# Five 8 KB buffers in place of four in a two-layer triangular convolution: upper loads, reloads of x and output stages

## The chip, the cores and the metric

The kernel runs on the 8 cores of one Trainium2 chip. Every core works on its own two channels and no core waits for another. The time is device microseconds of the slowest core, the median of several runs.

## The reference, cut to what matters

There are 16 channels of 2048 by 2048. Two layers follow each other, and each adds to x a depthwise convolution of the normalised x. The image is masked to its lower triangle ahead of the convolution, and the result is masked again, so above the diagonal the output is x itself. The normalisation takes its mean and variance over a group of two channels, the upper triangle included.

```python
def layer(x, weight):                                # weight (16, 6, 11)
    g = x.reshape(1, 8, 2, 2048, 2048)               # 8 groups of 2 channels
    m, s = g.mean((2, 3, 4)), g.var((2, 3, 4))
    n = ((g - m) / sqrt(s + 1e-5)).reshape(x.shape)
    y = depthwise_conv(where(lower, n, 0), weight, pad=5)
    return x + where(lower, y, 0)

x = layer(x, L0_conv_weight)
x = layer(x, L1_conv_weight)
```

## The kernel before, in words

**Tiling.** A core holds one group, so two channels. The lower triangle of a channel is cut into 16 chunks q = 0 to 15 of 128 columns, and a chunk is kept as patches of 8 rows by 16 columns, one patch position to a partition. Chunk 0 has 2,048 words in a partition, and each later one has 128 less. All chunks of both channels stay in the on-chip array `store`. The strict upper triangle of a channel is cut into 8 flat pieces of 1 MB, so there are 16 upper pieces. They are read only for the statistics, and they go to the output by a copy from DRAM to DRAM.

**Buffers.** `big_all` (line 315) is a row of `NBIG` = 4 buffers of `BIG_WORDS` = 2,064 words (8 KB) in each partition. It has three uses, one after the other:

- In the first stage upper piece n is loaded into buffer n mod `NBIG` (`load_up`, lines 560 to 567). The load waits until piece n − `NBIG` has been counted. Twelve of the pieces are counted by VectorE with batch-norm statistics (line 856). Pieces 5, 7, 9 and 11 are summed by ScalarE (`sum_up`, line 705), since `UPS_SUMMED` names them.
- In the second stage buffers 0 and 1 hold chunk 0 of the two channels in split form. Buffers 2 and 3 are a ring of `XS_SPACE` = 2 × `BIG_WORDS` words for 22 reloads of x (`load_xs`, lines 577 to 583). `ring_places` (lines 260 to 269) lays the reloads one behind the other and goes back to the start when one doesn't fit. `XS_AFTER[k]` is the latest earlier reload whose place reload k overwrites; reload k waits until VectorE has mixed that one in. Reloads 0 to 9 overwrite none.
- In the third stage the outputs of layer 1 go round `NOUT` = `NBIG` − 2 + 1 = 3 stages: `edges_flat`, buffer 2 and buffer 3 (`out_at`, line 435). Step s may write its stage when the store of step s − `NOUT` has landed (line 792 on ScalarE, line 1086 on VectorE).

**First stage.** SyncE issues all loads in one order, `FIRST`: chunks of the lower triangle with upper pieces between them, and pieces 9 to 15 at the end. ScalarE shifts each chunk, GpSimd masks its diagonal, VectorE counts it. TensorE meanwhile convolves the chunks 5 to 15 of layer 0 without the normalisation ("early", 22 of them), since the scale can be put in later. Early units 0 to 18 run ahead of the statistics, and the last three after them. VectorE counts in the fixed order `COUNT_ORDER`; after piece 13 it aggregates what it has (lines 865 to 881), then counts pieces 14 and 15. The sum of these statistics over the partitions is a matmul of TensorE (line 1299), which all the rest waits for.

**Second stage.** Chunks 0 to 4 and an extra strip are convolved in 12 steps. After each step VectorE mends the diagonal (lines 1007, 1010), ScalarE writes the high half of the result and then its sum of squares (lines 769 and 739), and VectorE writes the low half (line 1016), which frees the step's PSUM banks. TensorE works one step ahead, so step s + 2 waits for line 1016 of step s. Between these the 22 early chunks are scaled (line 1021), corrected on GpSimd (lines 645 to 650), and x is added back from its reload (line 1027, a "mix"). The order of VectorE, ScalarE and GpSimd is the string `PLAN0`, written out by hand. SyncE issues the reloads in order; ahead of the first reload with `XS_AFTER` ≥ 0 it issues four upper copies from DRAM to DRAM, and after that one ahead of every odd k, until eight are out (lines 590 to 595).

**Third stage.** 32 steps of layer 1. The ten steps with q under 5 are plain convolutions (line 1130); for the others TensorE works on differences of neighbouring rows (line 1266) in one or two parts. ScalarE takes the first result out of PSUM (line 798), VectorE adds the other two (lines 1093, 1094) and in the gaps prepares the later chunks (lines 1101, 1103, 1075 to 1077). GpSimd adds a correction, then SyncE stores the stage (line 599) and issues one of the other eight upper copies, beginning with step 1.

Of the kernel before, what the change touches and what calls it, by code (L numbers as in the profile page):

```python
# [18 lines left out]
CPG = C // CORES  # L19
# [33 lines left out]
UP_PIECES = 8  # L53
UP_WORDS = (W - 1) * H // 2 // (UP_PIECES * P)
NUP = CPG * UP_PIECES
NBIG = 4
NOUT = NBIG - CPG + 1
UP_LAST = 2
UPS_AFTER_LOWS = 8
# [8 lines left out]
def nc_of(q):  # L68
    return NI - IPC * q
# [8 lines left out]
BIG_WORDS = TPC * (PAD + NI)  # L78
# [181 lines left out]
def ring_places(sizes, space):  # L260

    at, after, p = [], [], 0
    for k, n in enumerate(sizes):
        if p + n > space:
            p = 0
        at.append(p)
        after.append(max([j for j in range(k) if at[j] < p + n and p < at[j] + sizes[j]], default=-1))
        p += n
    return at, after


XS_SPACE = 2 * BIG_WORDS
XS_RING, XS_AFTER = ring_places([TPC * nc_of(q) for _, q in FORMS], XS_SPACE)


# [27 lines left out]
def conv_kernel(nc, xl, xu, xs, w_bands, cst, cst16, out_l, out_u):  # L303
    nc.disable_value_cache = True
    ctx = ExitStack()
    with ctx:
        def sb(name, shape, dt):
            return ctx.enter_context(nc.sbuf_tensor(name, shape, dt))

        def sem(name):  # L310
            return ctx.enter_context(nc.semaphore(name))

        store = [sb(f"store{ch}", [P, STORE_WORDS], F32) for ch in range(CPG)]
        tile_m1 = [sb(f"tile_m1_{ch}", [P, T1_WORDS], F32) for ch in range(CPG)]
        big_all = sb("big", [P, NBIG * BIG_WORDS + 2 * TPC], F32)
        big = [big_all[:, k * BIG_WORDS:(k + 1) * BIG_WORDS] for k in range(NBIG)]
        bands = sb("bands", [P, 2, CPG, 2, 2, P], F32)
# [174 lines left out]
        s_low = [sem(f"low_loaded{n}") for n in range(len(LOWS))]  # L492
        s_up = [sem(f"up_loaded{k}") for k in range(NBIG)]
        s_shift = sem("shift_ready")
# [56 lines left out]
        def _(sp):  # L551
# [8 lines left out]
            def load_up(n):  # L560
                if n >= NBIG:
                    if n - NBIG in UPS_SUMMED:
                        sp.wait_ge(s_up_sum, 2 * (UPS_SUMMED.index(n - NBIG) + 1))
                    else:
                        sp.wait_ge(s_bn, BN_UPTO[UP, n - NBIG])
                ch, k = divmod(n, UP_PIECES)
                sp.dma_start(big[n % NBIG][:, 0:UP_WORDS], xu[ch][k]).then_inc(s_up[n % NBIG], 16)
# [887 lines left out]
```

## Time and profile before

| | us |
|---|---|
| median of 3 runs | 412.74 (412.61 to 414.59) |
| span of the profiled execution, slowest core (core 6) | 413.4 |
| spans of the eight cores in it | 406.9 to 413.4 |
| TensorE busy on core 6 | 382.6 (93%) |
| VectorE busy | 282.7 (68%) |
| ScalarE busy | 210.1 (51%) |

The page gives no time of the profiled execution besides its span, so the span stands for it; it is 0.66 us above the median of the runs. PE is TensorE, DVE VectorE, ACT ScalarE, POOL GpSimd and SP SyncE, whose entries are all issues of DMAs. A row "X <- Y" says that X waited until Y ended. In a timeline the bracket at the end of a row is the idle time of that engine just before it, and what ended it.

### The profile page before, as it was taken

Reading aid. Unit: us, or ns where it says so; the run is one execution under the profiler, and the core shown is the slowest. Engines: PE = TensorE matmul, PEld = TensorE weight load, DVE = VectorE, ACT = ScalarE, POOL = GpSimd, SP = SyncE. Lnnn points to the kernel's source line nnn. Section 1 sums busy time; section 2 is a strip of 40 time slices with the busy share of each in tenths; the row PEclk is TensorE's granted clock in tenths of the full one; section 3 lists DMA queues with packets and bytes.
Section 4 is the critical chain, followed back from the end, with each engine's and each line's share of the span. In section 5 each row is a group of like instructions: output and inputs, shape, how many; then the busy total and the mean of one; then the engine's idle time right before and its main releaser. Section 6 shows DMA issues by size and latency. Waiting matters only on the chain.

```text
span 413.4 us, 6257 instructions; the slowest of 8 cores (406.9 to 413.4 us)
## 1 busy us (share of the span) xinstructions
PE 382.6 (93%) x2332; PEld 247.6 (60%) x2332; DVE 282.7 (68%) x612; ACT 210.1 (51%) x268; POOL 66.2 (16%) x182
## 2 busy tenths in 40 slices
PE   4999999999946999999996998999999988899994
PEld 1895758777623655565553554555566655675683
DVE  2176787637697999989875438244999987863443
ACT  2341945976812577887565751214546634432222
POOL 1220411102000036211311002121000100010123
PEclk8788999999995999999999899999999998999998
DMA  8999999999745992643796000469999997333332
GB/s 215 304 332 309 328 327 338 335 329 329 257 142 122 227 177 73 202 113 107 209 205 223 0 2 1 157 142 203 205 203 194 204 224 243 135 122 147 140 136 96
DMA packets 15806, 80.16 MB, mean 194 GB/s; under 512 B 1952, under 2 KB 4384, under 8 KB 15008
## 3 DMA queue, kind: packets, MB, share of 16 engines
q1 hardware_dynamic: 15776, 79.77, 68.2%
q8 instruction: 18, 0.29, 0.3%
q14 instruction: 12, 0.10, 0.1%
HBM read 61.94 MB, written 34.59 MB: 234 GB/s over the span
## 4 chain that ended last, share of the span: by engine, by line
PE 51%; DMA 20%; DVE 17%; issue 5%; ACT 4%; POOL 1%; SPq 1%; POOLq 0%; DVEq 0%; ACTq 0%
PE psum L1130 33%; PE psum L1266 13%; DMA big<-xu 8%; DMA big<-xs 5%; DMA out_l<-big 5%; DVE store L1101 3%; PE psum L1317 2%; PE psum L1192 2%; DVE bn L856 2%; DMA store<-xl 1%; PE psum L1287 1%; DVE big L1103 1%; DVE big L996 1%; ACT junk L705 1%; DVE big L1087 1%
## 5 line engine op out<-in xcount | busy, mean ns | idle before, releaser
L1130 PE MATMUL psum<-store,wparts 128*128 128x376 f16 (+21 forms) x804 | 132.2, 323 | 3.2 <-DVE store L1016 3.2
L1130 PE MATMUL psum<-store,bands 128*128 128x384 f32 (+23 forms) x384 | 119.2, 460 | 4.7 <-POOL store L625 4.7
L1130 PEld LDWEIGHTS psum<-store,wparts 128*128 128x128 f16 x804 | 76.9, 97 | 55.6 <-issue 5.5
L1130 PEld LDWEIGHTS psum<-store,bands 128*128 128x128 f32 x384 | 72.8, 203 | 38.6 <-issue 14.6
L1266 PE MATMUL psum<-store,wparts 128*128 128x336 f16 (+26 forms) x618 | 62.6, 254 | 6.7 <-DVE big L1094 4.7
L1266 PEld LDWEIGHTS psum<-store,wparts 128*128 128x128 f16 x618 | 42.7, 97 | 22.0 <-issue 7.6
L856 DVE BATCH_NORM_STATS2 bn<-store 128x6 f32<-128x512 f32 (+4 forms) x88 | 43.4, 562 | 17.1 <-POOL store L625 17.1
L798 ACT ACTIVATE big<-psum,sc 128x352 f32<-128x352 f32 (+14 forms) x25 | 18.1, 726 | 62.3 <-PE psum L1266 30.9
L856 DVE BATCH_NORM_STATS2 bn<-big 128x6 f32<-128x512 f32 (+1 forms) x48 | 29.5, 679 | 24.5 <-DMA big<-xu 24.5
L718 ACT ACTIVATE store<-store,sc 128x128 f32<-128x128 f32 (+15 forms) x32 | 36.9, 1193 | 10.9 <-DMA store<-xl 10.9
L697 ACT ACTIVATE store<-psum 128x128 f32<-128x128 f32 (+10 forms) x22 | 17.6, 804 | 40.0 <-PE psum L1130 33.6
L1130 PE MATMUL psum<-big,wparts 128*128 128x504 f16 (+5 forms) x162 | 33.3, 351 | 0.2 <-DVE store L996 0.2
L798 ACT ACTIVATE edges<-psum,sc 128x320 f32<-128x320 f32 (+10 forms) x13 | 9.7, 745 | 34.4 <-PE psum L1130 15.5
L1027 DVE SCALAR_TENSOR_TENSOR store<-store,big 128x128 f32<-128x128 f32 (+10 forms) x22 | 20.8, 963 | 8.3 <-DMA big<-xs 6.6
L1101 DVE SCALAR_TENSOR_TENSOR store<-store,sc 128x704 f16<-128x704 f32 (+10 forms) x44 | 25.1, 611 | 2.1 <-ACT store L805 2.1
L625 POOL TENSOR_TENSOR store<-store,cst 128x128 f32<-128x128 f32 x32 | 13.5, 423 | 77.8 <-ACT store L718 77.7
L739 ACT ACTIVATE junk<-store,sc 128x128 bf16<-128x128 f32 (+10 forms) x22 | 20.5, 932 | 9.7 <-DVE store L1027 8.2
L1093 DVE SCALAR_TENSOR_TENSOR big<-psum,sc,big 128x352 f32<-128x352 f32 (+9 forms) x19 | 10.2, 539 | 20.9 <-ACT big L798 20.9
L1130 PEld LDWEIGHTS psum<-big,wparts 128*128 128x128 f16 x162 | 15.6, 97 | 14.8 <-DVE store L996 0.5
L1016 DVE SCALAR_TENSOR_TENSOR store<-psum,sc,store 128x1920 f16<-128x1920 f32 (+3 forms) x8 | 16.1, 2014 | 8.5 <-ACT junk L739 8.5
L805 ACT ACTIVATE store<-store,sc 128x1408 f16<-128x1408 f32 (+10 forms) x22 | 21.7, 987 | 0.0
L739 ACT ACTIVATE junk<-psum,sc 128x256 bf16<-128x256 f32 (+5 forms) x12 | 18.4, 1531 | 0.0
(212 smaller groups left out, 406.4 us busy)
## 6 DMA issues: line engine op xcount, KB each, us to landing
big<-xu SPq DMA_DIRECT2D x16, 1023.5 KB, 22.7
out_u<-xu SPq DMA_DIRECT2D x16, 1023.5 KB, 16.5
store<-xl SPq DMA_DIRECT2D x2, 1032.0 KB, 12.2
store<-xl SPq DMA_DIRECT2D x2, 968.0 KB, 25.8
store<-xl SPq DMA_DIRECT2D x2, 904.0 KB, 26.1
out_l<-big SPq DMA_DIRECT2D x2, 896.0 KB, 11.3
store<-xl SPq DMA_DIRECT2D x2, 840.0 KB, 28.7
store<-xl SPq DMA_DIRECT2D x2, 776.0 KB, 28.9
```

The lines of the kernel that those rows point to most:

```text
L625: G.tensor_tensor(strip, strip, mask_x, ALU.mult).then_inc(s_masked, 1)
L697: A.activation(raw_of(ch, q), early_ps(k), ACT.Identity).then_inc(s_raw, 1)
L718: A.activation(x, x, ACT.Identity, bias=NEG_SHIFT).then_inc(s_shifted, 1)
L739: return A.activation(o, src, ACT.Square, scale=scale, accum_out=slot(1))
L798: A.activation(out, src, ACT.Identity, scale=KS1[ch], bias=OB[ch]).then_inc(s_out_a, 1)
L805: A.activation(af_of(*SPLITS[k])[:, 0], paired(raw_of(*SPLITS[k])), ACT.Identity, scale=SZ).then_inc(s_fhi, 1)
L856: V.bn_stats(bn[:, 6 * at:6 * at + 6], src[:, a:a + width]).then_inc(s_bn, 1)
L1016: V.scalar_tensor_tensor(lo[:, :, PAD:], ps0(k), ZSM[ch] if q < 0 else ZS[ch], hi[:, :, PAD:], ALU.mult, ALU.subtract).then_inc(s_zlo, 1)
L1027: V.scalar_tensor_tensor(raw_of(ch, q), raw_of(ch, q), 1.0, tiled(form_of(k)), ALU.mult, ALU.add, accum_out=form_sums[:, ch, at:at + 1]).t ...
L1101: V.scalar_tensor_tensor(af[:, 1, :, r], v, SZ, af[:, 0, :, r], ALU.mult, ALU.subtract)
L1130: ins = T.matmul(out[:, t:t + cnt, o:o + width], wt, src[:, :, p0:p0 + width], start=b not in seen, stop=last_of[b] == n)
L1266: ins = T.matmul(out[r][:, t:t + cnt, k0:], wt, src[:, :, k0:], start=r not in started, stop=last_of[r] == j)
```

## The change

```diff
--- before.py
+++ after.py
@@ -53,7 +53,7 @@
 UP_PIECES = 8
 UP_WORDS = (W - 1) * H // 2 // (UP_PIECES * P)
 NUP = CPG * UP_PIECES
-NBIG = 4
+NBIG = 5
 NOUT = NBIG - CPG + 1
 UP_LAST = 2
 UPS_AFTER_LOWS = 8
@@ -269,7 +269,7 @@
     return at, after
 
 
-XS_SPACE = 2 * BIG_WORDS
+XS_SPACE = (NBIG - CPG) * BIG_WORDS
 XS_RING, XS_AFTER = ring_places([TPC * nc_of(q) for _, q in FORMS], XS_SPACE)
```

`CPG` is 2. Everything else follows from `NBIG`:

- Upper piece n waits for piece n − 5 instead of n − 4. For the last ones: piece 9 waits for the count of 4 (it was the sum of 5), 11 for the count of 6 (sum of 7), 13 for the count of 8 (sum of 9), 15 for the count of 10 (sum of 11); 10, 12 and 14 wait for the sums of 5, 7 and 9 (they were the counts of 6, 8 and 10).
- Twelve reloads overwrite none in place of ten. `XS_AFTER` of reloads 12 to 21 is 4, 7, 9, 10, 13, 14, 15, 15, 15, 11; it was 8, 11, 12, 12, 14, 15, 15, 16, 17, 17. The four upper copies go out ahead of reload 12 (it was 10), the other four ahead of reloads 13, 15, 17 and 19 (they were 11, 13, 15 and 17).
- `NOUT` is 4. The stages are `edges_flat` and buffers 2, 3 and 4, and step s waits for the store of step s − 4.

## Rows read from the trace of the kernel before

**Rows 1.** The page: its head.

```profile
span 413.4 us, 6257 instructions; the slowest of 8 cores (406.9 to 413.4 us)
```

**Rows 2.** Waits of TensorE, core 6: us in total, times, longest us.

```profile
PE psum L1299 <- DVE sc L890: 9.0, 1, 9.0
...
PE psum L1266 <- DVE big L1094: 4.7, 3, 3.3
PE psum L1130 <- DVE store L1016: 3.2, 1, 3.2
...
PE psum L1130 <- DVE store L996: 0.2, 1, 0.2
```

**Rows 3.** Waits of SyncE's queue, core 6: us in total, times, longest us.

```profile
SPq L583 <- DVE store L1027: 82.8, 9, 29.1
...
SPq L567 <- ACT junk L705: 28.8, 4, 12.6
```

**Rows 4.** Timeline of SyncE near 97.5 us: start us, us, what.

```profile
97.51 0.33 SPq L567 DMA_DIRECT2D big<-xu  x1
```

**Rows 5.** Chain that ended last, load of upper piece 13: start us, us, what.

```profile
105.95 7.82 DMA big<-xu
```

**Rows 6.** Windows: stretch, us, PE busy (x), PEclk, DMA share, GB/s.

```profile
105.40:107.90 2.50, 2.50 (x10) 1.00 0.35 115
```

**Rows 7.** Timeline of VectorE, 105 to 127 us: pieces 13, then 14 and 15.

```profile
113.79 2.47 DVE L856 BATCH_NORM_STATS2 bn<-big 128x6 f32<-128x512 f32 x4 [0.94 <-DMA big<-xu]
...
121.47 4.84 DVE L856 BATCH_NORM_STATS2 bn<-big 128x6 f32<-128x512 f32 x8
```

**Rows 8.** Windows after two gaps of TensorE; columns as in Rows 6.

```profile
127.60:135.20 7.60, 7.60 (x14) 0.58 0.88 193
...
226.20:229.60 3.40, 3.40 (x12) 0.50 0.13 51
```

**Rows 9.** Chain that ended last, 190 to 226 us: reload 17.

```profile
210.17 11.36 DMA big<-xs
```

**Rows 10.** Timeline of all engines, 205 to 226 us, core 6.

```profile
205.73 0.33 SPq L583 DMA_DIRECT2D big<-xs  x1
...
208.64 1.49 DVE L1027 SCALAR_TENSOR_TENSOR store<-store,big 128x1280 f32<-128x1280 f32 x1 [2.01 <-DMA big<-xs]
...
215.11 1.47 ACT L739 ACTIVATE junk<-store,sc 128x1408 bf16<-128x1408 f32 x1 [3.42 <-DVE store L1027]
...
215.38 1.92 DVE L1021 TENSOR_SCALAR store<-store,sc 128x896 f32<-128x896 f32 x3
...
220.15 0.20 ACT L739 ACTIVATION_READ_ACCUMULATOR junk<-psum,sc 128x1 f32 x1
221.56 1.62 DVE L1027 SCALAR_TENSOR_TENSOR store<-store,big 128x1408 f32<-128x1408 f32 x1 [4.26 <-DMA big<-xs]
...
223.11 2.21 DVE L1016 SCALAR_TENSOR_TENSOR store<-psum,sc,store 128x1920 f16<-128x1920 f32 x1
...
225.47 0.86 PE L1130 MATMUL psum<-store,wparts 128*128 128x416 f16 x4 [3.20 <-DVE store L1016]
```

**Rows 11.** Timeline of all engines, 337 to 343 us, core 6.

```profile
340.42 1.18 ACT L798 ACTIVATE big<-psum,sc 128x352 f32<-128x352 f32 x2 [3.11 <-DMA out_l<-big]
341.17 0.58 DVE L1093 SCALAR_TENSOR_TENSOR big<-psum,sc,big 128x352 f32<-128x352 f32 x1 [0.89 <-ACT big L798]
...
342.52 0.75 PE L1266 MATMUL psum<-store,wparts 128*128 128x352 f16 x2 [3.27 <-DVE big L1094]
```

**Rows 12.** Waits of TensorE on core 1; columns as in Rows 2.

```profile
PE psum L1266 <- DVE big L1094: 3.6, 3, 2.3
PE psum L1130 <- DVE store L1016: 2.9, 1, 2.9
```

**Rows 13.** Timeline of all engines, 398 us to the end, core 6.

```profile
404.82 2.04 PE L1266 MATMUL psum<-store,wparts 128*128 128x128 f16 x54 [0.50 <-DVE edges L1094]
...
406.58 0.46 ACT L798 ACTIVATE big<-psum,sc 128x128 f32<-128x128 f32 x1 [1.76 <-DMA out_l<-big]
...
408.02 0.86 PE L1266 MATMUL psum<-store,wparts 128*128 128x64 f16 x27 [1.16 <-DVE big L1094]
```

**Rows 14.** All cores: us from first to last instruction, granted clock.

```profile
core 1: 411.4 us, clock 0.964
```

**Rows 15.** Upper copies, line 587 on core 6.

```profile
DMA to landing us min/median/max: 8.5/16.5/29.2
```

## The prediction

> **What bounds the kernel now.** I read the page first, then TensorE's waits, then SyncE's own waits, and last the timelines around each place where the two meet. TensorE is busy for 93% of the 413.4 us [rows 1], so there is little to win but its gaps. They are few [rows 2]: 9.0 us ahead of the matmul that sums layer 0's statistics, 3.2 us in the second stage for line 1016, 3.3 us at one place of the third stage for line 1094, and some near the end. A fifth buffer can only act where a buffer is waited for. The list of SyncE's waits shows two of the three rings [rows 3]: 82.8 us for mixes ahead of reloads of x, and 28.8 us for ScalarE's sums ahead of upper loads. Most of that costs nothing, as the data come in time anyway. What counts is where a late buffer reaches a TensorE gap, and there are four such places.
>
> **Term 1, the upper loads.** Piece 13 is the last one that VectorE counts before it aggregates. It was issued at 105.95 us and landed 7.82 us later [rows 5]. VectorE was free by then and waited 0.94 us for it [rows 7]. Now piece 13 waits for the count of piece 8 and not for the sum of piece 9; in this trace that count let piece 12 go at 97.51 us [rows 4], 8.4 us sooner. Would it land sooner? Just as piece 13 was issued the DMA engines ran dry: from 105.4 to 107.9 us their share was 0.35 [rows 6], so about 2.5 × 0.65 = 1.6 us of transfer time lay idle, more than the 0.94 wanted. VectorE is serial here, so it gains those 0.94 us and no more: its aggregates follow unchanged, and it starts on pieces 14 and 15 at 121.47 − 0.94, when they should be there. TensorE starts again 0.94 us sooner, but at half clock: from 127.6 to 135.2 us the granted clock was 0.58 on average [rows 8], mostly the 1.2 GHz level. If that stretch ends when it did, the early matmuls finish only 0.47 sooner; TensorE's 0.2 us wait for line 996 [rows 2] goes as well, which makes 0.67. **Between 0 and 0.94; I take 0.8**, between 0.67 and 0.94, as the idle DMA time is larger than the wait.
>
> The Trainium skill (DMA: Bandwidth & Descriptors, Rules for kernel authors) speaks against this term: transfers from several queues share the same 16 DMA engines, so starting more of them at once saves only the issue time. Carried over to loads issued earlier it would make the term 0, and the sum below 6.4 instead of 7.2. The share of 0.35 in rows 6 is why I follow the row.
>
> **Term 2, the reloads.** In the second stage TensorE waited 3.20 us until 225.47 for line 1016 of step 8, so its own work had ended at 222.27 [rows 10]. VectorE had stood in front of that line: it waited 4.26 us for reload 17, mixed it in 1.62 us and then ran line 1016 in 2.21 us. Reload 17 was issued at 210.17 us, after mix 15, and took 11.36 us [rows 9]. Now it follows mix 14, and that mix released reload 16 at 205.73 us in this trace [rows 10]. With the same 11.36 us it lands at 217.1 us; VectorE finished the work before that mix at 215.38 + 1.92 = 217.30. So the wait goes even if the transfer is no quicker.
>
> Then ScalarE is late next. Line 1016 also needs its sum of squares, which ended at 220.35 [rows 10]. With nothing else changed, line 1016 would end at 220.4 + 2.2 = 222.6 and leave a gap of 0.5 us. But that sum was late too: ScalarE had waited 3.42 us for mix 16, which lay behind another DMA wait of VectorE of 2.01 us (reload 15) [rows 10]. Reload 15 now follows mix 10 instead of mix 12. With 2 us off, line 1016 ends near 220.6, 1.6 us ahead of TensorE. **Gap: 3.2 us, between 0 and 3.2.** The later steps follow the same pattern, so they move along, and the statistics of layer 1 with them.
>
> After that gap TensorE ran 3.4 us at a granted clock of 0.50, the 1.2 GHz level [rows 8], which is 1.7 us of lost work. Without a gap there is no reason for the drop. **Clock: 1.7 us, between 0 and 1.7.**
>
> **Term 3, the output stages in the middle.** ScalarE waited 3.11 us until 340.42 for a store to land: step 10 took the stage of step 7. With four stages it takes that of step 6, whose store was issued a step earlier. TensorE's gap here is 3.27 us, but most of it isn't the store's. VectorE was busy up to 0.89 us before line 1093 [rows 11], so it can only start 0.89 us sooner. Core 1 confirms it, since its gap at this line is 2.3 us [rows 12]. **0.9 us**; the rest stays, and the half clock after it too. The bounds are 0 and 3.3.
>
> **Term 4, the output stages at the end.** ScalarE waited 1.76 us until 406.58 for a store before step 29. TensorE did steps 29 and 30 in one run from 404.82 to 406.86. Step 31, as large as step 30, took 0.86 us [rows 13], so step 29 ended at 406.0. ScalarE could have started 0.6 us sooner, and the last matmuls, waiting behind it by 1.16 us, would follow. **0.6 us, between 0 and 1.2.**
>
> **What is moved and costs nothing.** Reloads 10 and 11 go out ahead of the first four upper copies, with two issues (0.33 us for one, rows 10) and 1 MB more in front of these. Nobody waits for an upper copy until the last instruction of SyncE, and the eight of the third stage still follow the outputs one by one. If that cover were gone, it would cost a copy's landing, 16.5 us in the median [rows 15]. No instruction is added on TensorE, VectorE, ScalarE or GpSimd. The waits are on earlier events throughout, except that reloads 12 to 21 each still stand behind an upper copy or another reload on SyncE's queue.
>
> **Sum.** 0.8 + 3.2 + 1.7 + 0.9 + 0.6 = 7.2 us off the span of 413.4, so 406.2. The median of the runs is 0.66 under that span, and I carry the difference: 412.74 − 7.2 = **405.5**. The slowest core must not change under this. Core 1, at 411.4 [rows 14], loses its 2.9 us gap [rows 12] and also term 1; by these alone it comes to 411.4 − 3.7 = 407.7, and with a half-clock stretch like that of core 6 it comes to 406.0. So it may end as late as core 6, by up to 1.5 us more.
>
> **The rivals.**
>
> *The upper loads come no sooner.* If the bytes bound them and the idle share was only the tail of a transfer, terms 2 to 4 remain: 412.74 − 6.4 = 406.3. Rows 6 speak against it, and VectorE's aggregates, which hide small shifts, for it. Chance 0.10.
>
> *The wait changes its name.* VectorE still comes late to line 1016, since ScalarE's sums or a GpSimd correction replace the reload. Half of gap and clock would stay: 412.74 − 7.2 + 2.5 = 408.0. For it speaks the margin of only 1.6 us; against it that each releaser in the chain moves as well. Chance 0.15.
>
> *The clock keeps its level once more.* If the slowest core also escapes the half-clock stretch behind term 3's shorter gap, it wins another 1.7 us: 403.8. Chance 0.10.
>
> *The ring does not do what it says.* Reload 17 lands as late as before, and the loads too: only terms 3 and 4 remain, 411.2. Against it stands the sum of 205.73 and 11.36 above. Chance 0.10.
>
> *Slower: a reload stuck behind upper copies.* On SyncE's queue reload 17 now comes right behind reload 16 and an upper copy, and upper copies took 8.5 to 29.2 us to land [rows 15]. TensorE resumes 3.9 us after reload 17 lands. Terms 1, 3 and 4 are worth 2.3 us, so the kernel is slower than before if it lands more than 2.3 us after the old 221.53, which is 18.1 us after its issue. At 29.2 us it lands at 234.9 and TensorE loses 13.4 us against before: 412.74 + 13.4 − 2.3 = 423.8. For it speaks the longest copy; against it, that one was the last of four issued together, and old reload 17, also behind an upper copy and a reload, took 11.36 us. Chance 0.05.
>
> **How the numbers follow.** The forecast has 0.50; its own range is 403.9 to 407.7. With the rivals of 403.8, 406.3 and part of 408.0 it reaches 8 in 10 from 403.2 to 409.6; left out are the 0.10 at 411.2, the 0.05 of slower and the far end of the renamed wait. A difference under 0.5% (2.1 us) can't be told from no change. Faster by more than that means below 410.7: 0.50 + 0.10 + 0.15 + 0.10 = 0.85. Within it lies the 411.2 case: 0.10. Slower: 0.05.
>
> **What would show it.** In the changed profile TensorE's waits should have no entry of 2 us or more for line 1016, and VectorE none for a reload at line 1027. The gap before line 1299 should be about 0.9 us shorter, with no low DMA share between 105 and 108 us. The gap for line 1094 near 335 us should be 2.3 us on every core, and ScalarE should wait for no store. The prediction is wrong if the line 1016 gap stays, if another gap of TensorE appears in the second stage, or if the four places clear and the span still doesn't fall.

## The result, and the profile after

The changed kernel takes 408.83 us in the median of four runs (408.59 at the lowest), against 413.50 us for the kernel before in the same session. One of the four, of 423.17 us, ran in a slower state, with a lower granted clock on the cores of one die; without it the median is 408.64, and the ratios and the medians of the experiments leave such runs out. The ratio is 0.9891 with a 95% interval of 0.9861 to 0.9921, so it is 1.1% faster. On another chip, beside three of the experiments, it was 411.78 against 417.42 us, ratio 0.9865 (0.9833 to 0.9898). 405.5 was predicted, with a range of 403.2 to 409.6: the sign holds, the range with 0.8 us to spare, and the forecast is 3.3 us too low. Of these 3.3 us, 0.76 is the kernel before itself, which stood at 412.74 when the forecast was made.

The page of the changed kernel begins so. Its execution took 409.02 us on the device, 1.8 us more than the longest span.

```profile
span 407.2 us, 6255 instructions; the slowest of 8 cores (403.6 to 407.2 us)
```

TensorE's waits on core 6, the slowest here as before (us in total, times, longest us; compare [rows 2]):

```profile
PE psum L1299 <- DVE sc L890: 9.9, 1, 9.9
...
PE psum L1266 <- DVE big L1094: 3.8, 4, 2.3
PE psum L1266 <- DVE edges L1094: 1.6, 1, 1.6
PE psum L1306 <- DVE sc L1033: 1.3, 1, 1.3
...
PE psum L1130 <- DVE store L996: 0.8, 1, 0.8
```

Line 1016 has no row any more: that gap is gone. The gap for line 1094 fell from 3.3 to 2.3. But the first one, for the statistics of layer 0, rose from 9.0 to 9.9. The waits of SyncE's queue [rows 3] have become shorter, as each waits for an earlier event:

```profile
SPq L583 <- DVE store L1027: 68.5, 7, 27.2
...
SPq L567 <- ACT junk L705: 19.5, 3, 11.3
```

Cut at the same events, the two spans of core 6 compare as follows (us; the sums of the columns are the spans):

```
                                                     before    after
start to the matmul of layer 0's statistics (L1299)  127.57   127.93    +0.4
from there to that of layer 1's statistics (L1306)   121.97   116.75    -5.2
from there to the end of the gap for L1094, step 10   92.98    91.99    -1.0
from there to the end                                 70.88    70.50    -0.4
```

**First stretch.** The chain that ended last, through upper piece 13 (start us, us, what; compare [rows 5, 7]):

```profile
98.04 16.08 DMA big<-xu
114.14 2.48 DVE bn L856 x4
116.69 2.42 issue
119.11 1.19 DVE sc L866
121.83 4.85 DVE bn L856 x8
```

Piece 13 was issued at 98.04 instead of 105.95 us, 7.9 us sooner, and took 16.08 instead of 7.82 us, 8.3 us more. It is counted 0.35 us later than before. The windows show what the DMA engines did meanwhile (stretch, us, busy time of PE, PEld, DVE, ACT and POOL with the number of instructions, PEclk, DMA share, GB/s):

```profile
105.40:107.90 2.50, 2.50 (x10) 1.69 (x9) 2.50 (x5) 0.93 (x2) 0.00 (x0) 1.00 0.99 373
107.90:114.00 6.10, 6.10 (x25) 4.11 (x25) 4.11 (x7) 5.53 (x5) 0.00 (x0) 1.00 1.00 338
114.00:120.00 6.00, 4.04 (x15) 2.31 (x14) 5.82 (x6) 0.92 (x1) 0.00 (x0) 1.00 0.27 109
```

The share of 0.35 [rows 6] is filled, as foreseen: it is 0.99 now. The pause has only moved behind 114 us, where the share is 0.27 (0.70 before). What came in sooner was piece 15: it landed at 119.08 instead of 120.25 us, and VectorE, which counts 14 and 15 only after its aggregates, at 121.83, had no use for it.

From the start to the landing of piece 13, before and after (columns as in [rows 6]):

```profile
0.00:113.77 113.77, 107.91 (x452) 0.94 0.94 309
0.00:114.12 114.12, 108.60 (x454) 0.97 0.96 315
```

Summed over its transfers, core 6 moved 35.16 MB before and 35.97 after. SyncE issues the same 49 transfers ahead of piece 13 in both kernels, and all of them had landed by then, so the 0.8 MB more are bytes of pieces 14 and 15.

**Second stretch.** Timelines of SyncE and VectorE, 206 to 216 us (compare [rows 10]):

```profile
206.09 2.66 SPq L583 DMA_DIRECT2D big<-xs  x2
208.80 0.52 SPq L587 DMA_DIRECT2D out_u<-xu  x1
...
208.98 2.34 DVE L1016 SCALAR_TENSOR_TENSOR big<-psum,sc,big 128x2048 f16<-128x2048 f32 x1
...
215.87 1.61 DVE L1027 SCALAR_TENSOR_TENSOR store<-store,big 128x1408 f32<-128x1408 f32 x1
```

Reload 17 goes out at 206.09 and lands 6.14 us later, at 212.24. VectorE mixes it at 215.87 with no wait in front (it had stood 4.26 us there). TensorE runs from 149.22 to 243.42 without a gap, and the clock keeps its upper level, 1.00 where [rows 8] had 0.50 (columns as in the windows above):

```profile
226.20:229.60 3.40, 3.40 (x24) 2.00 (x22) 2.08 (x1) 2.73 (x6) 0.00 (x0) 1.00 0.00 0
```

**Third stretch and the rest.** VectorE and TensorE at step 10 (compare [rows 11]), then TensorE's last gap (compare [rows 13]):

```profile
334.99 0.42 DVE L1077 TENSOR_TENSOR store<-store 128x256 f32<-128x256 f32 x1
335.33 0.58 DVE L1093 SCALAR_TENSOR_TENSOR big<-psum,sc,big 128x352 f32<-128x352 f32 x1
...
336.67 0.61 PE L1266 MATMUL psum<-store,wparts 128*128 128x352 f16 x3 [2.28 <-DVE big L1094]
...
401.88 0.86 PE L1266 MATMUL psum<-store,wparts 128*128 128x64 f16 x27 [0.77 <-DVE big L1094]
```

VectorE now goes from its preparations (line 1077) to line 1093 without a pause, so what is left of the gap is its backlog. ScalarE has no wait for a store left in its list. The last gap fell from 1.16 to 0.77.

### The profile page after: what moved, and what is told of

Same layout as the page of the kernel before. It is cut to its first block, busy times and chain, and to the rows that moved or that the text cites. A ratio compares the mean times of both kernels' runs of the same rounds, so it can differ in the third digit from the quotient of the medians.

```text
span 407.2 us, 6255 instructions; the slowest of 8 cores (403.6 to 407.2 us)
## 1 busy us (share of the span) xinstructions
PE 379.9 (93%) x2332; PEld 247.3 (61%) x2332; DVE 282.7 (69%) x612; ACT 210.5 (52%) x268; POOL 69.0 (17%) x182
## 4 chain that ended last, share of the span: by engine, by line
PE 56%; DMA 18%; DVE 12%; SPq 7%; ACT 3%; issue 3%; POOL 0%; POOLq 0%; DVEq 0%; ACTq 0%
PE psum L1130 39%; DMA big<-xu 18%; PE psum L1266 13%; SPq L558 6%; DVE bn L856 4%; PE psum L1317 2%; PE psum L1287 1%; DVE big L996 1%; DVE store L1101 1%; SPq L567 1%; DVE big L1093 1%; DVE big L1094 1%; ACT big L798 1%; DVE store L996 1%; ACT store L749 0%
## 5 line engine op out<-in xcount | busy, mean ns | idle before, releaser
L1130 PE MATMUL psum<-store,wparts 128*128 128x376 f16 (+21 forms) x804 | 130.2, 320 | 0.0
L1130 PE MATMUL psum<-store,bands 128*128 128x384 f32 (+23 forms) x384 | 118.0, 456 | 4.3 <-POOL store L625 4.3
L798 ACT ACTIVATE big<-psum,sc 128x352 f32<-128x352 f32 (+14 forms) x29 | 20.8, 718 | 73.5 <-PE psum L1266 38.2
L1093 DVE SCALAR_TENSOR_TENSOR big<-psum,sc,big 128x352 f32<-128x352 f32 (+9 forms) x22 | 11.6, 526 | 21.9 <-ACT big L798 21.9
L1101 DVE SCALAR_TENSOR_TENSOR store<-store,sc 128x704 f16<-128x704 f32 (+10 forms) x44 | 25.1, 611 | 2.1 <-ACT store L805 2.1
L1087 DVE TENSOR_SCALAR big<-psum,sc 128x960 f32<-128x960 f32 (+4 forms) x7 | 8.5, 1208 | 17.1 <-PE psum L1130 13.7
```

The costliest lines, as they stand in the source:

```text
L798: A.activation(out, src, ACT.Identity, scale=KS1[ch], bias=OB[ch]).then_inc(s_out_a, 1)
L1101: V.scalar_tensor_tensor(af[:, 1, :, r], v, SZ, af[:, 0, :, r], ALU.mult, ALU.subtract)
L1130: ins = T.matmul(out[:, t:t + cnt, o:o + width], wt, src[:, :, p0:p0 + width], start=b not in seen, stop=last_of[b] == n)
```

## The experiments

The kernels ran in three groups, each on one chip with the kernel before beside it. Ratios are to that kernel.

**One ring at a time.** Three kernels take the change apart. The first gives only the upper loads five buffers:

```diff
-NOUT = NBIG - CPG + 1
+NOUT = 3
-XS_SPACE = (NBIG - CPG) * BIG_WORDS
+XS_SPACE = 2 * BIG_WORDS
```

> The kernel before with the upper pieces alone going round five buffers; the reloads keep their ring of two and the outputs their three stages. Theory (in the first stage the bytes bind, not the buffers): piece 13 is issued some 8 us sooner than before and lands within 1 us of the old time; the matmul of the statistics (line 1299) starts within 0.5 us of before in the mean over the cores; the gap for line 1016 stays at 2 to 3.5 us and the one for line 1094 at 3.3; the time is within 0.7 us of the kernel before, a ratio of 0.998 to 1.002. Rival (the prediction's term 1): the matmul starts 0.9 us sooner and the time falls by 0.8 us, ratio 0.998.

Measured: 417.79 us, ratio 1.0028 (1.0011 to 1.0045). So it is not 0.8 us faster but 1.2 us slower, by 0.5 to 1.9. Neither theory had that. Line 1016's gap stayed (2.9 us on its slowest core), and on that core the gap for line 1094 was 4.7 us, so not all of the 1.2 us need lie in the first stage.

The second leaves the upper pieces on four of the five buffers (a constant `NLD` = 4 takes the place of `NBIG` in the loads and their counts) and the outputs on three stages:

```diff
+NLD = 4
-NOUT = NBIG - CPG + 1
+NOUT = 3
...
-                sp.dma_start(big[n % NBIG][:, 0:UP_WORDS], xu[ch][k]).then_inc(s_up[n % NBIG], 16)
+                sp.dma_start(big[n % NLD][:, 0:UP_WORDS], xu[ch][k]).then_inc(s_up[n % NLD], 16)
```

> The kernel before with the ring of the reloads alone made three buffers long; upper pieces go round four and the outputs round three stages. Theory (the reloads carry nearly the whole gain): no gap of TensorE for line 1016 in the second stage, no half clock behind it, the time falls by 3.4 to 4.9 us, ratio 0.988 to 0.992; the gap for line 1094 stays at 3.3 us. Rival (the parts need each other, or the stages carry much): the time falls by under 2 us, ratio over 0.995.

Measured: 412.00 us, ratio 0.9888 (0.9865 to 0.9911), so by the ratio 4.7 us faster. No core has a gap for line 1016, and from one statistics matmul to the next it takes 116.7 to 116.8 us on each. The gap for line 1094 was 2.3 us on six cores, and 3.15 and 3.7 on two.

The third has `NLD` = 4, `XS_SPACE` = 2 × `BIG_WORDS` and four stages.

> The kernel before with the output stages alone made four; upper pieces go round four buffers and the reloads round two. Theory: the gap for line 1094 at step 10 falls from 3.3 to 2.3 us, ScalarE waits for no store, TensorE's last gap shrinks by 0.4, and the time falls by 1.3 us, ratio 0.997; the gap for line 1016 stays. Rival (the store wait only hides VectorE's backlog): the gap stays at 3 us or more and the time within 0.5 us.

Measured: 415.62 us, ratio 0.9978 (0.9963 to 0.9994), so 0.9 us faster. Every core has 2.3 us at step 10, and ScalarE waits for a store on one core only, for 0.6 us. The three ratios multiply to 0.9894, against 0.9891 and 0.9865 for the whole change: the parts hardly help or hinder each other, and the reloads carry all but 0.9 us of what is gained.

**Why reload 17 was late.** In the kernel before it went out behind an upper copy, 4.1 us after that copy's issue. Two kernels leave the ring at two buffers and take the copies away.

```diff
-UPPER_FIRST, UPPER_B = 4, 8
+UPPER_FIRST, UPPER_B = 4, 4
```

> The kernel before with its ring of two, but only four of the upper copies in the second stage; the other four, which stood between the reloads, follow the outputs of the third stage. Theory A (reload 17 was late because an upper copy was just ahead of it on the queue): reload 17 is issued near 210 us as before but lands within 7 us, by 217; VectorE does not wait for it, the gap for line 1016 falls below 1 us and the time by 3 to 5 us less whatever the stores of the third stage lose. Theory B (the ring alone: it is issued too late): it lands at 220 or later and the gap stays at 2.5 us or more.

Measured: 428.40 us, ratio 1.0271 (1.0246 to 1.0297). Theory A is right about the second stage: no core has a gap for line 1016, and that stage takes 116.7 to 116.8 us, as with the longer ring. But the stage afterwards loses far more. Its DMA issues (KB, median us to landing), then its waits, on the slowest core:

```profile
big<-xs SPq DMA_DIRECT2D x2, 704.0 KB, 4.4
out_l<-big SPq DMA_DIRECT2D x2, 704.0 KB, 25.1
```

```profile
ACT big L798 <- DMA out_l<-big: 24.2, 5, 7.6
...
ACT edges L798 <- DMA out_l<-edges: 7.6, 2, 7.2
```

A reload of 704 KB lands in 4.4 us where it took 9.5 in the median of the two before. A store of the same size behind the extra copies takes 25.1 us, and ScalarE stands 32 us for stores. So in both places a copy cost the transfer behind it. The next kernel puts the four copies where nothing else is wanted:

```diff
-UPPER_FIRST, UPPER_B = 4, 8
+UPPER_FIRST, UPPER_B = 4, 4
...
                 load_xs(k)
+            for _ in range(4):
+                store_upper(n_upper)
+                n_upper += 1
```

> The kernel before, four buffers throughout, with the four upper copies that stood between its reloads issued right behind the last reload, so that they run while no other transfer is wanted (the DMA engines moved nothing from about 225 to 258 us); the third stage keeps its eight. Theory (reload 17 was late because of the copies between, and a ring of three is only one way round them): every reload after the ninth lands within 7 us, no gap of TensorE for line 1016, the third stage as before, and the time falls by 3.4 to 4.9 us, ratio 0.988 to 0.992, without a fifth buffer. Rival (the length of the ring itself matters): the gap stays at 2 us or more and the ratio above 0.996.

Measured: 409.85 us, ratio 0.9877 (0.9840 to 0.9914), with four buffers. Its issues of reloads, and TensorE's waits on its slowest core, core 6 (lines are shifted by 3):

```profile
big<-xs SPq DMA_DIRECT2D x2, 704.0 KB, 4.5
```

```profile
PE psum L1302 <- DVE sc L893: 8.9, 1, 8.9
PE psum L1269 <- DVE big L1097: 5.1, 3, 3.6
...
PE psum L1309 <- DVE sc L1036: 1.3, 1, 1.3
```

Line 1019, where line 1016 now stands, has no row; the gap at step 10 is 3.6 us, as the stages are still three. Over the eight cores reload 17 took 4.7 to 6.5 us from issue to landing, against 11.1 to 13.4 us in the kernel before. The theory holds: the whole gain of the reloads is to be had without a buffer, from the place of four issues.

The Trainium skill (DMA: Bandwidth & Descriptors, Queues, rings and completion order) says that each DMA engine takes the descriptors of a queue in the order of its ring. The trace agrees: on SyncE's queue a 704 KB reload right behind a copy took 11.36 us [rows 9], and 4.5 us in the median of two with no copy ahead.

**Why the loads came no sooner.** The first kernel is the changed one with its upper pieces put back to four buffers (`NLD` = 4, all else as changed).

> The changed kernel with the upper pieces alone put back to four buffers; reloads round three, outputs round four stages. Theory (bytes bind the first stage, the fifth buffer does nothing there): the matmul of the statistics starts within 0.5 us of the kernel with five in the mean over the cores, and the ratio is that of the changed kernel, 0.989, within 0.002. Rival 1 (the earlier loads cost something, as the first run's ratio of 1.003 hints): 0.7 to 1.2 us faster than the changed kernel, ratio 0.986 to 0.987. Rival 2 (term 1 as predicted): 0.8 us slower, ratio 0.991.

Measured: 408.56 us, ratio 0.9841 (0.9805 to 0.9877). That is below the theory's 0.989 and nearest to Rival 1, and Rival 2's 0.991 lies outside the interval. But the changed kernel did not run beside it, and its own ratio was 0.9891 and 0.9865 on two other chips. More can be read from the landings (means over the eight cores of each profile, us; no last entry where ScalarE sums piece 13):

```
                    upper ring   piece 12   piece 13   piece 15   L1299
kernel before           4         109.23     112.51     119.14    126.3
changed kernel          5         109.75     112.71     118.46    126.5
group 1  reloads        4         111.07     114.67     121.03    128.5
         stages         4         110.80     114.30     120.88    128.1
         copies         4         110.79     114.36     120.59    128.2
         loads          5         112.30     115.21     120.67    129.0
group 2  idle           4         109.39     112.90     119.60    126.7
         no loads       4         108.99     112.19     118.88    126.0
         splits         5         109.95     113.07     118.98    126.9
         sum of 13      5         110.74     113.49     119.42       -
group 3  four           4         110.51     114.29     120.75       -
         changed        5         111.90     115.20     121.03    129.0
         best           5         112.04     115.01     120.64       -
```

Two things can be read here. In all of these kernels in which VectorE counts piece 13, the matmul of line 1299 starts 13.8 us after that piece has landed, so this landing sets the end of the stage. And five buffers never bring it sooner: within each group, and in the first pair, pieces 12 and 13 land later with five, by 0.2 to 1.8 us, though they are issued 6 to 8 us ahead, while piece 15 lands about when it did. That fits Rival 1, and most of the 1.2 us of the loads alone: line 1299 starts 0.5 to 0.9 us later there than with four in its group.

The second kernel asks directly whether bytes bind, by loading half of pieces 12 and 13 in the changed kernel.

```diff
+                words = UP_WORDS // 2 if n in (12, 13) else UP_WORDS
-                sp.dma_start(big[n % NBIG][:, 0:UP_WORDS], xu[ch][k]).then_inc(s_up[n % NBIG], 16)
+                sp.dma_start(big[n % NBIG][:, 0:words], xu[ch][k][:, 0:words]).then_inc(s_up[n % NBIG], 16)
```

> The changed kernel loading only half of upper pieces 12 and 13, so 1 MB less (the rest of both buffers is counted as it stands, so the statistics are not those of x). Theory (bytes bind the end of the first stage): piece 13 lands 2 to 3 us sooner than in the changed kernel on the same chip although it is issued no sooner, and the matmul of the statistics starts 1.3 to 2.3 us sooner in the mean over the cores. Rival (the issue of the loads, or the path of one load, binds): both within 0.5 us.

Its measure is the changed kernel once more, on the same chip:

> The changed kernel once more, on the chip of the three runs beside it, as their measure. Theory: ratio 0.989 within 0.004, no gap for line 1016 on any core, and the matmul of the statistics 13.8 us after the landing of piece 13 in the mean over the cores, as in the first profile (112.7 and 126.5 us).

Measured: the changed kernel again 411.78 us, ratio 0.9865 (0.9833 to 0.9898), no gap for line 1016 on any core, and 129.0 − 115.2 = 13.8 us, as expected. With the halves piece 13 landed at 111.28 instead of 115.20 us in the mean, 3.9 us sooner, though issued no sooner (98.8 and 98.6 us), and line 1299 began at 125.87, 3.1 us sooner; the run took 407.5 us. Both are more than the theory's 2 to 3 and 1.3 to 2.3 us, and far from the rival's 0.5: the bytes of pieces 12 and 13 bind, not the issue.

**Taking the first stage's end off VectorE.**

```diff
-UPS_SUMMED = (5, 7, 9, 11)
+UPS_SUMMED = (5, 7, 9, 11, 13)
```

> The changed kernel with piece 13 summed by ScalarE as well, so that VectorE aggregates while piece 13 is summed. Theory (not the landing of piece 13 but VectorE's work behind it, 2.5 us of counting and 5.2 us of aggregates in a row, sets the end of the first stage): VectorE begins to aggregate some 3 us sooner, and the matmul of the statistics starts about 1.9 us sooner; the time falls by 1.5 to 2 us against the changed kernel, ratio 0.984 to 0.986. Rival (the landing of pieces 14 and 15 binds too): under 0.5 us, ratio 0.988 or more.

Measured: 408.05 us, ratio 0.9839 (0.9798 to 0.9881). Line 1299 starts 12.7 us after the landing of piece 13 in the mean, so 1.1 sooner and not 1.9. Timelines of VectorE and TensorE on core 0:

```profile
117.64 0.16 DVE L869 TENSOR_REDUCE sc<-acc_up 128x2 f32<-128x10 f32 x1 [0.80 <-ACT junk L705]
...
125.25 0.56 PE L1299 MATMUL psum<-sc,ones 128*128 128x4 f32 x2 [7.36 <-DVE sc L890]
```

VectorE aggregates early, then waits 0.80 us for ScalarE's sum, which stands behind an early result of TensorE. TensorE's gap here is 7.3 to 7.4 us on all eight cores: the end of the stage now follows TensorE's own work. So only part of the theory came true. The ratio is where the theory put it, but the changed kernel did not run on that chip.

**What term 3 left.**

```diff
-SPLIT_SLOT0 = 3
+SPLIT_SLOT0 = 2
```

> The changed kernel with the splits of layer 1 begun one step sooner (after step 2 instead of 3), so that VectorE, idle for 8.9 and 4.4 us around 261 to 279, is not behind at step 10. Theory (the 2.3 us that term 3 left are VectorE's backlog, not the stages): the gap for line 1094 at step 10 falls below 0.7 us, the half clock behind it goes on every core, and the gap of 1.6 us at step 12 shrinks as well; the time falls by 3 to 5 us against the changed kernel, ratio 0.977 to 0.982. Rival 1 (the backlog only moves on): the gap returns a step or two later, within 1 us of the changed kernel. Rival 2 (ScalarE now stands in step 2 for TensorE's step 3 and holds up what follows): a new gap of TensorE near step 4 or 5 of 1 us or more, ratio above 0.990.

Measured: 406.65 us, ratio 0.9803 (0.9767 to 0.9838). TensorE's waits on its slowest core:

```profile
PE psum L1266 <- DVE big L1094: 3.0, 4, 1.5
...
PE psum L1266 <- DVE edges L1094: 1.0, 1, 1.0
```

The gap at step 10 fell from 2.3 to 1.5 us on every core, not below 0.7, and the one at step 12, which had been 1.6 us on five cores and 0.9 on three, is 1.0 on all eight. The half clock behind step 10 is gone on all eight: 1.00 from 336 to 341 us, where the changed kernel had 0.66 to 0.78 on five cores from 336.5 to 341.5. No gap appeared near step 4. So the remainder was VectorE's backlog at least in part, as one step sooner takes away about a third of it. The rest, in the timeline of VectorE on core 5:

```profile
334.91 0.36 DVE L1077 TENSOR_TENSOR store<-store 128x192 f32<-128x192 f32 x1
335.18 0.58 DVE L1093 SCALAR_TENSOR_TENSOR big<-psum,sc,big 128x352 f32<-128x352 f32 x1
```

VectorE makes the differences for step 10 just ahead of step 10's own result.

**All of it, with five buffers and with four.** Both kernels have the sum of piece 13, the earlier splits, four copies behind the last reload, and these differences between the two parts of the step. One is made from the changed kernel, the other from the kernel before.

```diff
                     if t1 < TPC:
+                        for k in splits_after(s):
+                            differences(k)
                         continue
...
-                for k in splits_after(s + 1):
-                    differences(k)
+                if s + 1 < NS1 and len(tiles_of(s + 1)) == 1:
+                    for k in splits_after(s + 1):
+                        differences(k)
```

> The changed kernel with the parts that helped put together: piece 13 summed by ScalarE, splits begun one step sooner, four upper copies moved behind the last reload, and the differences of steps 10 to 12 made between the two parts of their step instead of ahead of it, since VectorE made them in front of line 1093 while TensorE stood still for 1.5 us. Theory: the gap at step 10 falls below 0.5 us and the one at step 12 below 0.5; the time falls by 4 to 6 us against the changed kernel, ratio 0.973 to 0.979. Rival (VectorE's backlog moves to the second part of the step): the gaps stay above 1 us in sum, ratio 0.980 or more.

> The kernel before with its four buffers and all parts of the run beside it: piece 13 summed by ScalarE, splits one step sooner, the four copies between the reloads moved behind the last one, differences of steps 10 to 12 inside the step. Theory (with the copies out of the way the fifth buffer is worth little): ratio within 0.004 of the same with five buffers, so 0.974 to 0.983. Rival (with the third stage quicker, three output stages bind: stores took 16 to 18 us to land while copies ran beside them): ScalarE waits for stores, TensorE's gaps for line 1094 come back at 2 us or more, ratio 0.985 or more.

The two differ in more than the buffer. With four buffers the four copies are those that stood between the reloads (`UPPER_B` = 4), so eight go beside the output stores as before. With five they are taken from the third stage (`UPPER_B` stays 8), so only four go beside the stores.

Measured with five buffers: 404.88 us, ratio 0.9710 (0.9679 to 0.9740), 6.9 us less than the changed kernel beside it, where 4 to 6 were expected. TensorE's waits on its slowest core, core 1 (lines shifted by 6):

```profile
PE psum L1305 <- DVE sc L893: 7.7, 1, 7.7
...
PE psum L1272 <- DVE big L1097: 1.5, 3, 0.8
PE psum L1312 <- DVE sc L1036: 1.3, 1, 1.3
```

No core has a gap between 245 and 388 us; the 1.5 us are the three at the very end. This version beats both kernels.

Measured with four: 410.80 us, ratio 0.9860 (0.9826 to 0.9893), 5.9 us more than with five. The waits are those of its rival. ScalarE's waits, and its timeline at step 11, on core 6:

```profile
ACT big L801 <- DMA out_l<-big: 5.6, 2, 3.7
```

```profile
342.11 1.18 ACT L801 ACTIVATE big<-psum,sc 128x352 f32<-128x352 f32 x2 [3.66 <-DMA out_l<-big]
```

With VectorE out of the way and eight copies beside the stores, three output stages bind. The loss is in the third stage: up to the statistics of layer 1 both kernels take the same (243.97 and 243.91 us in the mean over the cores), and from there 162.6 us against 157.3. But it is not shown to be the stage's own, as the copies differ too. The store of step 8, for which step 11 waits here, is issued near 324 us in both. On the slowest core, with four buffers and then with five (KB, us to landing):

```profile
out_l<-big SPq DMA_DIRECT2D x1, 768.0 KB, 18.3
```

```profile
out_l<-big SPq DMA_DIRECT2D x1, 768.0 KB, 3.3
```

With stores of 3.3 us three stages might do as well; four buffers with only four copies beside the stores were not tried. The kernel with earlier splits, which has four stages and eight copies but not the last edit, waited for no store and took 159.7 us for this part on its chip, 2.9 us less than the 162.6 here. So with eight copies the fourth stage seems to be worth more than the 0.9 us that it was in the kernel before; but chips differ too (161.9 and 162.4 us for the changed kernel on two of them).

## Why the prediction was right or wrong

**Term 1 failed, in its sign.** It said 0.8 us sooner; the loads alone made the kernel 1.2 us slower, 2.0 us off. The step that failed is the question "Would it land sooner?", answered from the idle share of the DMA engines. The share was there and was filled, but not with piece 13: that landing waits for bytes (half of 12 and 13 gone, 3.9 us sooner), and the bytes that moved besides were those of pieces 14 and 15, which nobody wanted sooner. By the landing of piece 13 these two had got 0.04 to 0.8 MB further than before on the eight cores, 0.45 in the mean; at 338 GB/s that is 1.3 us of transfer time (an estimate), most of the 1.6 us that had been idle. How they got ahead of piece 13 on the same queue isn't shown. The first rival had this mechanism and put 406.3 on it, with too small a chance of 0.10.

The rule of the Trainium skill (DMA: Bandwidth & Descriptors, Rules for kernel authors) that was set against this term would have made it 0. The traces agree as far as nothing was won; they show a loss of 0.5 to 1.9 us on top.

**Term 2 was right in size.** 3.2 + 1.7 = 4.9 us were predicted; core 6 lost 5.2 between the two statistics, and the reloads alone gave 4.7. The gap and the half clock went together, and ScalarE, named as late next, left no gap. The sum took the transfer at its old 11.36 us; it took 6.14, since the copy is now further ahead. What the prediction didn't see is that the copy was the cause: without copies ahead, the same ring of two has no gap. The slower rival had its eye on that mechanism, but as a danger of the change, whereas the kernel before was already paying for it.

**Term 3 was right, and so was what it left.** 0.9 predicted, 1.0 measured on core 6, 2.28 us left. Earlier splits took a third of that away, and with the differences moved as well it was gone, so it was VectorE's backlog. **Term 4 was mis-sized**: 0.6 predicted, 0.4 measured, as the last gap fell only from 1.16 to 0.77. Together the stages gave 0.9 us in the median, not 1.5; at step 10 seven of the eight cores already had 2.3 us before (core 1: [rows 12]) and had nothing to win there.

**From span to median.** Without term 1 the sum is 413.4 − 6.4 = 407.0, and the span measured is 407.2. Yet the runs fell by 4.7 us and not by 6.2. The step at fault is the carrying over of the 0.66 us. The changed kernel's execution took 1.8 us more than its span, and the other executions on record 1.8 to 2.3 us more than theirs. So the profiled one of the kernel before, whose span the prediction took for its time, took at least 415.2 us, 2.5 above the median. It was slow by losses that the change removes, as it seems: the second stretch took 118.7 to 123.3 us on its cores before, and 116.7 to 116.8 after. What its slowest core loses is then more than what the median had to lose. No other execution of that session was traced. Of the 7.2 us forecast, 1.0 was thus missing in the span, by term 1, and 1.5 in the step from the span to the runs; that the range held owes something to its width.

## What to carry to other kernels

Before a buffer is added for a late transfer, look at what stands ahead of that transfer on its queue: four issues moved into a stretch with idle DMA gave as much as the buffer. Idle DMA time ahead of a late load is no gain for it as long as other loads can fill it; ask whose bytes come in sooner and who wants them. And what a buffer is worth changes with the rest: the fourth output stage was worth 0.9 us while VectorE was late at the same place, and seems to be worth more once it isn't, as long as copies slow the stores (18.3 us for one beside them, 3.3 without). Before two kernels are set side by side for one buffer, see that the copies stand in the same places.

## What the runs showed of the hardware that was not expected

- In the kernel before the DMA engines of core 6 nearly stood still for 2 us while a copy and two reloads were outstanding (columns as in the windows of the first stretch). Each of the other cores shows a share of 0.00 to 0.30 in one such stretch of 2 us between 210 and 216 us. The cause is open.

```profile
214.00:216.00 2.00, 2.00 (x13) 1.03 (x12) 1.97 (x5) 0.89 (x1) 0.00 (x0) 1.00 0.05 6
```

- A load issued 7.9 us sooner landed 0.35 us later (core 6), with the DMA engines full meanwhile.
- A store of 768 KB took 3.3 us to land with no upper copy beside it, and 18.3 us with copies.
- After gaps of about 2.3 us at step 10 TensorE's clock fell to its lower level on five of eight cores of the changed kernel and stayed up on three, with the same program; after gaps of 1.5 us it stayed up on all eight.
